# Where layer 0's bias is added, and the order of row 0's adjacency sum, in an eight-core graph-network kernel

## The edit

Layer 0's bias comes out of GpSimd. It is loaded by ScalarE's DMA queue to partitions 0 and 32 of a zeroed tile (rows of 64), VectorE splits it into its two parts between the two halves of row 0's normalisation, and eight matmuls of 64 rows by 256 columns with a tile of ones put it into the four projection banks (ps_z, ps_v) ahead of everything that is summed there. The warm-up turns become 20 instead of 24, and the 6 turns after the arrival of adj's first tile are gone. Row 0's sum runs k = 0, 1 for both banks, and then k = 2, 3 for bank 0 and after it for bank 1. The projection of row 0 takes its parts in another order: those of bank 0 first. GpSimd subtracts W0's high part right after its adj tile, and begins the third gate weight's accumulating DMA with the other two. VectorE splits the first mixed bank ahead of two centre operations of row 1.

```diff
@@ tiles
-        bias_row = sb("bias_row", [P, D])
+        TWO = 2 * SQUARE
+        bias_whole = sb("bias_whole", [TWO, D])
+        bias_parts = sb("bias_parts", [TWO, D], F32R)
+        one_each = sb("one_each", [TWO, P])
+        ones = sb("ones", [TWO, P], F32R)
@@ sync
-            sp.dma_start(bias_row[:], l0_bias.partition_broadcast(P)).then_inc(bias_row_loaded, 16)
@@ gpsimd
+            pool.memset(bias_whole[:], 0.0).then_inc(bias_zeroed, 1)
             pool.memset(ident[:], 0.0).then_inc(zeroed, 1)
...
+            pool.memset(one_each[:], 1.0).then_inc(ones_set, 1)
...
-            def add_bias(s, b):
-
-                pool.wait_ge(xn_ready, T * s + HALF * (b + 1))
-                for t in range(b * HALF, (b + 1) * HALF):
-                    ins = pool.tensor_tensor(xs[s][:, t, :], xs[s][:, t, :], bias_row[:], ALU.add)
-                ins.then_inc(xb_ready, 1)
-
             pool.wait_ge(consts_ready, 1)
             inverse_std(0, 0)
             inverse_std(0, 1)
             adj_rest(2)
-            pool.wait_ge(bias_row_loaded, 16)
-            add_bias(0, 0)
+            weight_rest(pool, W0)
             inverse_std(1, 0)
-            weight_rest(pool, W0)
-            add_bias(0, 1)
             inverse_std(1, 1)
-
-            pool.wait_ge(nat_lo_ready, T * 2)
-            add_bias(1, 0)
-            add_bias(1, 1)
             inverse_std(2, 0)
             gate_sum(W4, 1)
             inverse_std(2, 1)
             gate_sum(W3, 0)
+            gate_sum(W5, 2)
...
             weight_rest(pool, W3)
-            gate_sum(W5, 2)
@@ tensor
+            def project_bias(s):
+                for t in range(T):
+                    pe.matmul(proj_bank[s][t // HALF][:, (t % HALF) * D:(t % HALF + 1) * D], ones[:], bias_parts[:],
+                              start=(t % HALF == 0), stop=False, skip_group_check=True)
...
-                                 start=(k == 0 and i == HIHI and t % HALF == 0),
-                                 stop=(k == J - 1 and i == LOHI and t % HALF == HALF - 1), skip_group_check=True)
+                                 start=False, stop=(k == J - 1 and i == LOHI and t % HALF == HALF - 1), skip_group_check=True)
...
-            WARM_TURNS, BRIDGING_TURNS = 24, 6
+            WARM_TURNS = 20
             pe.wait_ge(ident_ready, 1)
             for _ in range(WARM_TURNS):
-                pe.transpose(ps_v[0][:, 0:P], ident[:], ident[:])
-            pe.wait_ge(adj_loaded[0], 16)
-            for _ in range(BRIDGING_TURNS):
-                pe.transpose(ps_v[0][:, 0:P], ident[:], ident[:])
+                pe.transpose(ps_r[0][:, 0:P], ident[:], ident[:])
+            pe.wait_ge(ones_ready, 1)
+            pe.wait_ge(bias_ready, 1)
+            for s in range(ROWS):
+                project_bias(s)
...
-            for k in range(T):
-                for i in (HIHI, LOHI):
+            for k in range(HALF):
+                for i in (HIHI, LOHI, HILO):
                     for j in range(J):
                         first_mix(k, i, j)
-                for j in range(J if k < HALF else 0):
-                    first_mix(k, HILO, j)
             for j in range(J):
+                for k in range(HALF, T):
+                    for i in (HIHI, LOHI):
+                        first_mix(k, i, j)
                 for k in range(HALF, T):
                     mm = first_mix(k, HILO, j)
                 mm.then_inc(adj_done, 1)
...
             pe.wait_ge(w_hi_ready[W0], 1)
-            for i in (HIHI, HILO):
-                if i == HILO:
-                    pe.wait_ge(w_lo_ready[W0], 1)
-                for k in range(J):
-                    if i == HIHI:
-                        pe.wait_ge(a_hi_ready, k + 1)
-                    for t in range(T):
-                        project(0, t, k, i)
+            pe.wait_ge(a_hi_ready, 1)
+            for t in range(T):
+                project(0, t, 0, HIHI)
+            pe.wait_ge(a_lo_ready, 1)
+            for t in range(T):
+                project(0, t, 0, LOHI)
+            pe.wait_ge(a_hi_ready, J)
+            for t in range(T):
+                project(0, t, 1, HIHI)
+            pe.wait_ge(w_lo_ready[W0], 1)
+            for k in range(J):
+                for t in range(T):
+                    project(0, t, k, HILO)
             pe.wait_ge(a_lo_ready, J)
             for t in range(T):
-                for k in range(J):
-                    mm = project(0, t, k, LOHI)
+                mm = project(0, t, 1, LOHI)
                 if t % HALF == HALF - 1:
                     mm.then_inc(proj_done, 1)
@@ scalar
+            act.wait_ge(bias_zeroed, 1)
+            for q in range(2):
+                act.dma_start(bias_whole[q * SQUARE:q * SQUARE + 1, :], l0_bias).then_inc(bias_loaded, 16)
             act.wait_ge(ident_ready, 1)
@@ vector
+            def split_bias():
+                low = slice(SQUARE, TWO)
+                dve.wait_ge(ones_set, 1)
+                dve.tensor_copy(ones[:], one_each[:]).then_inc(ones_ready, 1)
+                dve.wait_ge(bias_loaded, 16 * 2)
+                dve.tensor_copy(bias_parts[:], bias_whole[:]).then_inc(bias_hi_ready, 1)
+                dve.wait_ge(bias_hi_ready, 1)
+                dve.tensor_tensor(bias_parts[low, :], bias_whole[low, :], bias_parts[low, :].bitcast(F32),
+                                  ALU.subtract).then_inc(bias_ready, 1)
+
...
             def residual(s, b):
-                dve.wait_ge(xb_ready, J * s + b + 1)
                 dve.wait_ge(proj_done, J * s + b + 1)
...
                 norm_eps(0, b)
                 center(0, b * HALF)
                 center(0, b * HALF + 1)
+                if b == 0:
+                    split_bias()
             center_rest(0, 0)
             center_rest(0, 1)
             adj_rest(0)
...
             norm_eps(1, 0)
+            split_mixed(0, 0)
             center(1, 0)
             center(1, 1)
+            split_mixed(0, 1)
             norm_stats(1, 1)
-            split_mixed(0, 0)
-            split_mixed(0, 1)
             norm_var(1, 1)
```

More of the change, by code:

```diff
@@ L101, in adjacency_blocks_kernel @@
         w_loaded = [sem(f"w_loaded{w}") for w in range(6)]
-        bias_row_loaded, gate_bias_loaded = sem("bias_row_loaded"), sem("gate_bias_loaded")
+        bias_zeroed, bias_loaded, gate_bias_loaded = sem("bias_zeroed"), sem("bias_loaded"), sem("gate_bias_loaded")
+        ones_set, ones_ready, bias_hi_ready, bias_ready = (
+            sem(k) for k in ("ones_set", "ones_ready", "bias_hi_ready", "bias_ready"))
         out_stored = sem("out_stored")
@@ L116, in adjacency_blocks_kernel @@
         gate_bias_ready = sem("gate_bias_ready")
-        stats_ready, var_ready, vareps_ready, rstd_ready, shift_ready, xn_ready, xb_ready, x2_ready = (
-            sem(f"{k}_ready") for k in ("stats", "var", "vareps", "rstd", "shift", "xn", "xb", "x2"))
+        stats_ready, var_ready, vareps_ready, rstd_ready, shift_ready, xn_ready, x2_ready = (
+            sem(f"{k}_ready") for k in ("stats", "var", "vareps", "rstd", "shift", "xn", "x2"))
         adj_done, proj_done, turned = sem("adj_done"), sem("proj_done"), sem("turned")
@@ L943 @@
         "l0_weight": tiled(np.asarray(L0_gnn_weight).T),
-        "l0_bias": np.asarray(L0_gnn_bias),
+        "l0_bias": np.asarray(L0_gnn_bias).reshape(1, D),
         "gate_weights": np.stack(gates),
```

## What the kernel has to compute

```python
h = relu(layernorm(x))                                    # x: 16 x 512 x 256
x = x + (einsum('nm,bmd->bnd', adj, h) @ L0_weight.T) + L0_bias   # layer 0, adj: 512 x 512
h = relu(layernorm(x))                                    # layer 1: 3 gated steps
for _ in range(3):
    a  = einsum('nm,bmd->bnd', adj, h);  av = concat(a, a)
    z  = sigmoid(av @ w3.T + b3 + h @ u3.T + bu3)
    r  = sigmoid(av @ w4.T + b4 + h @ u3.T + bu3)
    hv = tanh(av @ w5.T + b5 + (r * h) @ u5.T + bu5)
    h  = (1 - z) * h + z * hv
out = x + h
```

## The kernel as it stood

| | us |
|---|---|
| median of 3 runs | 152.68 (152.66 to 152.77) |
| profiled execution, its own time | 152.87 |
| its span on the slowest core | 151.3 |
| spans of the 8 cores | 150.4 to 151.3 |
| PE (TensorE matmuls) busy | 143.7 (95%) |
| DVE (VectorE) busy | 108.4 (72%) |
| ACT (ScalarE) busy | 76.0 (50%) |
| POOL (GpSimd) busy | 30.1 (20%) |
| TensorE's part of the chain that ended last | 90% |

### One profiled run, no edit

One profiled execution on the slowest core, in us unless ns is written; L12 is line 12 of the kernel. 1 busy time (PEld: TensorE's weight loads), 2 busy tenths in 40 slices (PEclk: granted clock), 3 DMA queues, 4 the chain that ended last, 5 costly groups with the idle time before them and its releaser, 6 DMA issues.

```text
span 151.3 us, 2561 instructions; the slowest of 8 cores (150.4 to 151.3 us)
## 1 busy us (share of the span) xinstructions
PE 143.7 (95%) x670; PEld 117.9 (78%) x670; DVE 108.4 (72%) x225; ACT 76.0 (50%) x138; POOL 30.1 (20%) x48
## 2 busy tenths in 40 slices
PE   4979999999999999999999999999999999999980
PEld 5866989888887888788888888887888878888980
DVE  0798989889498995968669768189491694464883
ACT  3283336665599532954248543467344483133640
POOL 1129959439000050000500005000032000000000
PEclk9999999999999999999999999999999999999999
DMA  4999201800300012110221101211003110030003
GB/s 120 217 261 325 87 4 10 119 12 2 69 6 0 0 39 71 47 46 9 57 60 47 45 5 35 65 51 52 10 16 80 48 49 20 0 139 6 0 0 139
DMA packets 8990, 8.96 MB, mean 59 GB/s; under 512 B 2064, under 2 KB 6288, under 8 KB 8976
## 3 DMA queue, kind: packets, MB, share of 16 engines
q1 hardware_dynamic: 8032, 7.48, 17.4%
q0 software_dynamic: 944, 1.31, 5.1%
HBM read 4.59 MB, written 1.05 MB: 37 GB/s over the span
## 4 chain that ended last, share of the span: by engine, by line
PE 90%; DMA 4%; issue 1%; ACT 1%; DVE 1%; SPq 1%; DVEq 0%; ACTq 0%
PE ps_a L337 26%; PE ps_z L347 8%; PE ps_z L346 8%; PE ps_z L348 8%; PE ps_v L347 7%; PE ps_v L346 7%; PE ps_v L348 7%; DMA staging<-adj_t 4%; PE ps_r L347 4%; PE ps_r L337 4%; PE ps_r L346 4%; PE ps_r L348 4%; PE ps_z L361 2%; PE ps_v L361 2%; PE ps_z L376 1%
## 5 line engine op out<-in xcount | busy, mean ns | idle before, releaser
L317 POOL DMA_DIRECT2D staging<-staging x16 | 8.0, 507 | 68.6 <-DVE staging L772 68.6
L570 ACT ACTIVATE a_hi<-ps_a 128x512 fp32r<-128x512 f32 x14 | 8.3, 597 | 18.5 <-PE ps_a L337 18.5
L735 DVE TENSOR_TENSOR a_lo<-ps_a,a_hi 128x512 fp32r<-128x512 f32 x14 | 9.4, 687 | 9.3 <-ACT a_hi L570 9.3
L337 PE MATMUL ps_a<-adj_hi,nat_hi 128*128 128x512 f32 x56 | 16.0, 399 | 0.0
L337 PE MATMUL ps_a<-adj_lo,nat_hi 128*128 128x512 f32 x56 | 15.6, 397 | 0.0
L337 PE MATMUL ps_a<-adj_hi,nat_lo 128*128 128x512 f32 x56 | 15.5, 396 | 0.0
L798 DVE TENSOR_TENSOR r<-ps_r,hu 128x512 f32<-128x512 f32 x12 | 8.3, 692 | 9.8 <-PE ps_r L348 9.7
L604 ACT ACTIVATE r<-r,gate_bias 128x512 f32<-128x512 f32 x12 | 8.4, 722 | 11.5 <-DVE r L798 11.5
L822 DVE TENSOR_TENSOR v<-v,z 128x512 f32<-128x512 f32 x10 | 6.9, 692 | 9.3 <-ACT v L632 9.3
L337 PEld LDWEIGHTS ps_a<-adj_hi,nat_hi 128*128 128x128 f32 x56 | 10.4, 188 | 2.8 <-issue 0.5
L337 PEld LDWEIGHTS ps_a<-adj_hi,nat_lo 128*128 128x128 f32 x56 | 10.5, 188 | 2.5
(11 more groups left out here) (109 smaller groups left out, 341.6 us busy)
## 6 DMA issues: line engine op xcount, KB each, us to landing
staging<-staging SPq DMA_DIRECT2D x48, 32.0 KB, 1.9
xs<-x SPq DMA_DIRECT2D x4, 256.0 KB, 5.1
staging<-adj_t SPq DMA_DIRECT2D x4, 256.0 KB, 6.8
outs<-xs SPq DMA_DIRECT2D x32, 32.0 KB, 1.9
w_sum<-gate_weights SPq DMA_DIRECT2D x3, 256.0 KB, 7.9
w_sum<-gate_weights POOLq DMA_DIRECT2D x3, 256.0 KB, 4.5
w_sum<-u_weights SPq DMA_DIRECT2D x2, 256.0 KB, 8.1
staging<-staging POOLq DMA_DIRECT2D x16, 32.0 KB, 1.8
```

The lines of the kernel that those rows point to most:

```text
L317: pool.dma_start(landed_square(e, (e + 2) % G), state_square(e, (e + 2) % G)).then_inc(opposite_moved[c], 16)
L337: return pe.matmul(mix_bank[q][j][:], rows[s][:, k, tile(j)], columns[:, k, :], start=start, stop=stop, skip_group_check=True)
L570: act.activation(to, sums, ACT.Copy).then_inc(a_hi_ready, 1)
L735: dve.tensor_tensor(to, sums, high.bitcast(F32), ALU.subtract).then_inc(a_lo_ready, 1)
```

## Timing with the edit

The edit cost 1.7% of the run time.

The changed kernel took 155.69 us as the median of 6 runs (154.16 to 156.22), against 152.72 us before (152.64 to 152.86): 1.0168 times the time before, 95% interval 1.0116 to 1.0219. The prediction said 152.6 us and at most 153.3. Two things stand out beside the median: the runs of the changed kernel differ by 2 us among each other where these six of the kernel before differ by 0.2, and the spans of its eight cores, 150.8 to 154.5 us in the profiled execution (156.22 us), differ by 3.7 us where those before differed by 0.9.

A forecast was written before the change was run, and what follows sets the result against it. The prediction took TensorE to bound the kernel once row 0's sum begins. Its terms, -0.5 - 0.05 + 0.4, were taken as about -0.1 to -0.2 us on 152.68, giving 152.6 us, range 152.0 to 153.3.

The forecast's parts named there:

- the loss of the six turns: Ahead of row 0's sum: losing the bridging turns brings at most 0.1 us, booked as minus 0.05.
- the bias matmuls fall into idle time: On TensorE during the warm-up: the eight bias matmuls fill idle time and cost nothing.
- a lesser risk: After the shorter warm-up: TensorE's clock may rise late; no size or chance of its own was given.
- The gap ahead of the projection: Between row 0's last mix matmuls and its projection: TensorE's 0.53 us gap closes, minus 0.5 us.
- The cost of the bias split on VectorE: In VectorE's chain: three bias operations take 0.75 us, delaying the first adj_lo to 10.45; TensorE waits 0.35 to 0.4 us.
- The strongest way to slower: Second adj_lo moves to about 11.2, onto GpSimd's subtraction; TensorE waits some 0.6 us more, kernel takes 153.2 us.

## Review

### Why the prediction was wrong

**The main cause is TensorE's rate, and it comes from the warm-up.** The change cuts the warm-up from 24 turns of the identity to 20, puts a wait for the bias behind them and drops the 6 turns that followed the arrival of adj's first tile. In two profiled executions of the changed kernel five of eight cores each ran part of row 0's sum at 0.427 us a matmul instead of 0.234, with the stretch from the sum's first matmul to the projection at 6.8 to 8.3 us, against 6.2 to 6.6 before. With the old warm-up put back and everything else of the change kept, the kernel took 153.26 us, 0.37% above the kernel before measured beside it; the changed kernel was 1.68% above it in one measurement and 1.04% in another. The kernel before with only the shorter warm-up took 154.1 us, 0.9% more. The time is the slowest core's, so one core of eight with the lower rate is enough, and how long the unluckiest core runs at it differs from execution to execution.

**The kernel before has late cores too, only fewer.** These percentages are mostly against its executions without such a core. Of its 35 executions beside the experiments 14 took 153.8 to 156.3 us, and in the comparison that gave 1.04% its median over all 13 executions is 154.52 us, against 154.82 over all 10 of the changed kernel. Every one of its cores that took 153.0 us or more (12 of 280) was granted 0.989 of the clock or less, and no other core less than 0.992, so there the rate had fallen as well. In the changed kernel 52 of 128 cores were granted 0.989 or less, at least one in every one of its 16 executions; with the old warm-up put back none of 80 was. Over all executions that kernel with the old warm-up is no slower than the kernel before: a mean of 153.22 us over 10, against 153.26 over the 22 on the same chip. No execution of the kernel before with a late core was traced. A likely reason is a late first tile of adj: in the changed kernel with the old warm-up and the bias split off VectorE, two cores waited 1.4 and 2.1 us for theirs, ran row 0's first matmuls at the lower rate, and took 153.9 and 153.5 us. So the shorter warm-up makes common what a late tile can bring about anyway.

**The rate fails in two ways, seen in the rows.** On some cores it rises too late. With 20 turns and the six later turns put back (155.32 us), TensorE turned for 4.5 us, waited 0.56 us for the bias, and on three cores ran the bias matmuls, the six turns and the sum's first matmuls at the lower rate; the sum started at 10.4 instead of 8.6 to 9.0 us. With 24 turns the cores that were still slow at their end went on into the bias matmuls without a break, and on all eight the rate had risen before the sum. On others it had risen and fell again: core 0 of the changed kernel did its bias matmuls at the higher rate, then waited 0.5 us for adj's high part, again for its low part, and fell:
```profile
8.00:10.00 2.00, 1.52 (x8) 1.00 1.04 268
10.00:12.00 2.00, 1.77 (x6) 0.52 0.85 297
12.00:14.00 2.00, 2.00 (x7) 0.63 0.94 277
14.00:16.00 2.00, 2.00 (x11) 1.00 0.94 322
```
These are windows of PE on that core: the stretch, its length, PE busy (instructions), granted clock, DMA share, GB/s. The clock is granted by half for over 3 us in all, and six matmuls there took 2.70 us (10.58 to 13.28) where six at 0.234 take 1.4. None of the eight traced cores fell in the kernel with only the six turns put back.

The Trainium skill, "TensorE: Matmul & The Clock Gate", Part 1, says that the throttled clock is the default and activity releases it, and that the same kernel can show different numbers of slow matmuls from run to run. The traces agree with both: in one execution of the changed kernel core 4 had it before its 20 turns ended (4.07 us for them, 4.50 on the cores without it) and core 3 only after 11 us, and in another execution other cores were late.

**The step that failed** is the price of the shorter warm-up. The prediction booked the loss of the six turns as a gain of 0.05 to 0.1 us, let the bias matmuls fall into idle time at no cost, and called a clock that rises late after the shorter warm-up "a lesser risk" without a price. The price was 12 matmuls at the lower rate, 2.3 us more (12 x (0.427 - 0.234)), on the slowest core of the second profiled execution, whose tile was in time; its rate had never risen before them, and its bias matmuls ran at the lower rate too. The core that lost most in the first one also ran 12 matmuls slowly, but behind a late tile. The rows that could have warned were in the trace before, on the very core that the prediction read:
```profile
1.90 5.35 PE L479 MATMUL ps_v<-ident 128*128 128x128 f32 x24 [1.90 <-POOL ident L252]
8.36 0.85 PE L482 MATMUL ps_v<-ident 128*128 128x128 f32 x6 [1.11 <-DMA staging<-adj_t]
9.09 0.70 PE L337 MATMUL ps_a<-adj_hi,nat_hi 128*128 128x512 f32 x2
```
All 24 turns started 0.21 us apart, and the six after the wait 0.12. The rise had come between 6.8 and 8.4 us, with at most 2.3 us to spare ahead of the sum at 9.1. One core was looked at; the time is set by the unluckiest of eight.

**The gap ahead of the projection did close**, as forecast: the last mix matmul is followed by the projection without a wait, and with the bias split also off VectorE the sum took 5.7 us on several cores, where 24 matmuls of 0.234 us are 5.6 us. But the forecast booked all 0.5 us as won, and this term failed as well: with the old warm-up and everything else of the change the kernel was still 0.37% slower. The best of the three undisturbed cores in the first profile of the changed kernel began row 1's projection at 23.50 us, 0.23 us earlier than a typical core before (23.73), and layer 1 at the same time (26.62 against 26.64); the other two were not even early (23.97 and 24.05 us). On the best core the second a_lo of row 1 is made from 25.24 to 25.92 us, behind the statistics of row 0's result in VectorE's order, and TensorE takes it up at 26.07; on the core before it ended at 25.95 and was taken up at 26.10. VectorE's chain was next in line, by less than the gap. The new order on the kernel before, with the bias still added by GpSimd, was slower (153.89 us, 0.74%): GpSimd's subtraction for W0 and the bias sums behind it ran beside VectorE operations that took 1.21 us instead of 0.17 and 1.43 instead of 0.88.

**The cost of the bias split on VectorE was sized right in kind, a little low in size**: 0.96 us (6.02 to 6.98) where 0.75 was estimated. The first adj_lo was done at 10.3 us on that core (10.45 was forecast), and TensorE waited 0.3 us for it on undisturbed cores. The split put back row 0's low part as well, which the forecast left out: on one of these cores TensorE waited another 0.35 us for that. With the old warm-up and the split moved to ScalarE and GpSimd these waits are gone, and the ratio to the kernel before was 1.0009 (0.998 to 1.0038) against 1.0037 (1.0022 to 1.0052) with the split on VectorE. That this difference is real is not shown, as the intervals overlap.

**The strongest way to slower that was named did not happen**: it had the second adj_lo pushed onto GpSimd's own subtraction and slowed by it. On an undisturbed core it took its normal 0.69 us (11.02 to 11.71), though GpSimd's subtraction began at 11.45; that one had moved as well, from 10.93.

**Left open.** The shorter warm-up alone accounts for 0.9% of the 1.0 to 1.7%; what the wait for the bias and the bias matmuls at the lower rate add to it was not measured by itself. How much of the last 0.37% is the later start of the sum behind 24 turns, bias matmuls and six turns, and how much VectorE's bias split, is not separated. Nor is how often adj's first tile comes late (9.8 us on one core of the first profile, 9.9 and 10.1 on two cores of the kernel with the split moved); no run shows that the change brings it about, and no trace shows what delayed the late cores of the kernel before.

### What to carry to other kernels

Warm-up work on TensorE is no filler: before shortening it or putting a wait behind it, look in the trace of every core at when the pace of its instructions doubles, and ask how much later that may come before real work runs at half speed. On a kernel timed by its slowest core, a change that gives each core a chance of losing 1 to 2 us costs most of that, whatever it wins on the typical core. And a gap closed on the bounding engine is won only as far as the next engine follows: here the lead was given back within two stages.

### What the runs showed of the hardware

The granted clock in the records does not tell of a rate that has not yet risen: core 3 of the changed kernel has 1.000 over its span, and its bias matmuls started 0.25 us apart where those of core 2 started 0.14 us apart. The pace of like instructions told both failures; the clock column only the fall.

Turns of the identity alone raised the rate: in the kernel before, core 1 finished 24 of them in 4.21 us, where core 7 took 5.35, with nothing else on TensorE yet.
```profile
1.90 4.21 PE L479 MATMUL ps_v<-ident 128*128 128x128 f32 x24 [1.90 <-POOL ident L252]
```
The Trainium skill, "TensorE: Matmul & The Clock Gate", Part 4, says that the higher clock does not engage for transpose mode; for the float32 turns here, which the kernel issues as transposes, the measurement says otherwise, and it decides.
